# Head 0's copies issued from two queues, and a new order of the first heads' steps

**Profiler page.** One profiled execution on the slowest core, in us unless ns is written; L12 is line 12 of the kernel. 1 busy time (PEld: TensorE's weight loads), 2 busy tenths in 40 slices (PEclk: granted clock), 3 DMA queues, 4 the chain that ended last, 5 costly groups with the idle time before them and its releaser, 6 DMA issues.

```text
span 304.1 us, 5243 instructions; the slowest of 8 cores (300.5 to 304.1 us)
## 1 busy us (share of the span) xinstructions
PE 288.2 (95%) x1762; PEld 258.2 (85%) x1762; DVE 219.2 (72%) x445; ACT 185.0 (61%) x363; POOL 179.4 (59%) x143
## 2 busy tenths in 40 slices
PE   6699996998999999999999999999999999989995
PEld 5578884877888889898988989899889889888995
DVE  4958785567686777877777778777777677576874
ACT  2346668376769575757575757576665666574362
POOL 3501316465554959696969697978889726271100
PEclk9689998699999999999999999999999999999999
DMA  6931249656763535355535344735343434300002
GB/s 152 276 98 38 58 116 186 161 172 139 194 159 81 145 85 122 113 130 181 146 104 127 106 119 127 213 114 128 81 118 89 99 76 98 78 0 3 0 2 69
DMA packets 20746, 34.23 MB, mean 113 GB/s; under 512 B 4592, under 2 KB 8176, under 8 KB 20720
## 3 DMA queue, kind: packets, MB, share of 16 engines
q1 hardware_dynamic: 20720, 33.90, 43.4%
HBM read 13.70 MB, written 0.52 MB: 47 GB/s over the span
## 4 chain that ended last, share of the span: by engine, by line
PE 85%; SPq 4%; DMA 4%; DVE 2%; ACT 2%; issue 2%; ACTq 0%; DVEq 0%
PE pj L772 40%; PE scores L772 18%; PE z_bank L883 16%; PE scores L915 4%; SPq L456 3%; DMA arena<-xk 2%; PE pj L925 2%; DMA raw_qkv<-wqkv 1%; PE scores L851 1%; PE z_bank L868 1%; PE pj L836 1%; ACT probs L606 1%; ACT k_hi L586 1%; PE scores L791 1%; ACT probsT_hi L615 0%
## 5 line engine op out<-in xcount | busy, mean ns | idle before, releaser
L534 POOL TENSOR_TENSOR probsT_lo<-arena,probsT_hi 128x1024 fp32r<-128x1024 f32 (+3 forms) x60 | 92.4, 1575 | 67.5 <-ACT probsT_hi L615 67.5
L606 ACT ACTIVATE probs<-scores,neg_max 128x256 f32<-128x256 f32 (+3 forms) x60 | 47.7, 794 | 40.2 <-DVE neg_max L706 38.9
L706 DVE CUSTOM_DVE_ANT_0 scores<-scores,hidden_keys 128x256 f32<-128x256 f32 (+1 forms) x64 | 53.0, 831 | 25.2 <-PE scores L772 25.2
L715 DVE STREAM_TRANSPOSE probs<-probs 128x256 f32<-128x256 f32 (+3 forms) x60 | 50.4, 841 | 8.8 <-ACT probs L606 8.7
L615 ACT ACTIVATE probsT_hi<-arena 128x1024 fp32r<-128x1024 f32 (+3 forms) x60 | 40.8, 739 | 0.0
L772 PE MATMUL scores<-k_hi,q_hi 128*128 128x512 f32 (+1 forms) x96 | 36.3, 378 | 3.3 <-ACT probs L606 2.0
L594 ACT ACTIVATE v_hi<-pj 128x512 fp32r<-128x512 f32 x32 | 19.1, 597 | 32.6 <-PE pj L772 32.6
L772 PE MATMUL pj<-w_v_hi,xT_hi 128*128 128x256 f32 x128 | 37.5, 293 | 1.3 <-DVE xT_lo L657 1.2
L772 PE MATMUL pj<-xT_hi,w_qk_hi 128*128 128x512 f32 x96 | 38.3, 399 | 0.0
L772 PE MATMUL pj<-xT_lo,w_qk_hi 128*128 128x512 f32 x96 | 37.7, 393 | 0.0
L772 PE MATMUL pj<-xT_hi,w_qk_lo 128*128 128x512 f32 x96 | 37.4, 390 | 0.0
(11 more groups left out here) (109 smaller groups left out, 685.8 us busy)
## 6 DMA issues: line engine op xcount, KB each, us to landing
arena<-probs SPq DMA_DIRECT2D x240, 80.0 KB, 2.1
raw_qkv<-wqkv SPq DMA_DIRECT2D x24, 256.0 KB, 3.7
raw_ff<-w SPq DMA_DIRECT2D x3, 704.0 KB, 5.0
raw_o<-wo SPq DMA_DIRECT2D x8, 256.0 KB, 3.1
raw_ff<-w SPq DMA_DIRECT2D x2, 640.0 KB, 6.9
arena<-xk SPq DMA_DIRECT2D x4, 256.0 KB, 5.5
stream<-xq SPq DMA_DIRECT2D x1, 512.0 KB, 8.8
out<-stream SPq DMA_DIRECT2D x2, 256.0 KB, 2.2
```

The source lines that it names most:

```text
L534: gp.tensor_tensor(turned_probs("lo", r), cells_of(turned[h % 2], r), turned_probs("hi", r).bitcast(f32), ALU.subtract).then_inc(pl_done, 1)
L606: sc.activation(cells_of(probs[h % 2][:, :], i), by_cell(src), ACT.Exp, bias=neg_max[:, h, i:i + 1], scale=-1.0, accum_out=row).then_inc(s ...
L706: ve.tensor_tensor_reduce(out=tile, in0=tile, in1=hidden_keys[:, S - keys_of(i):], scale=1.0, scalar=LARGEST, op0=ALU.add, op1=ALU.min, ac ...
L715: ve.transpose(own, own).then_inc(tr_done, 1)
```

**Timings so far.**

| what | before |
|---|---|
| median of 3 runs | 305.54 us |
| profiled execution | 305.95 us, span 304.1 us on the slowest core |
| PE, PEld busy | 95%, 85% of the span |
| DVE, ACT, POOL busy | 72%, 61%, 59% |
| chain that ended last | PE 85%, SP's queue 4%, DMA 4% |
| transfers | 34.23 MB, copies of probabilities 240 of 80.0 KB, 2.1 us from issue to landing |

**Computes.**

```python
x = x + attention(layernorm(x), W_K, W_Q, W_V, W_O)
x = x + ffn(layernorm(x), w1, w2, w3)
# attention, for each head
k, q, v = einsum('hd,pd->ph', W, ln(x))        # three projections, d=256, h=128
a = softmax(where(causal, q @ k.T, -1e10) / sqrt(128))
out = W_O @ concat_over_heads(a @ v)
# ffn: ternary w, hidden = sigmoid(x @ Q(w1).T) * (x @ Q(w2).T), out = hidden @ Q(w3).T
```

**Patch.** Of head 0's sixteen copies, SP issues the eight of row blocks 0 and 1 and POOL's queue issues the eight of row blocks 2 and 3. POOL's stand behind its split of the second V group and ahead of the splits of the weights that go with head 0, and they wait for the same block turns. They count on a semaphore of their own, which ScalarE waits for beside the old one. Copies of all later heads stay with SP. PE runs five 128x128 matmuls of the identity between the turn of the second input block and the first V projection, with results that nothing reads. The lists are reordered: V(0,1) goes behind QK(0,0), both remaining turns go ahead of it, PH(0,0) goes ahead of QK(2,1) on ScalarE, and in the repeated lists O(-2,1) goes ahead of QK(1,2). VectorE's lists (not shown) follow the same orders.

```diff
--- before.py
+++ after.py
@@ -41,17 +41,18 @@
 HW = Q // HALVES
 LAST = H - 1
 BY_HALF = LAST - 1
+POOL_FROM = 2
 WARM_UP = 10
 
 PE_BEFORE = [
-    ("L", 0, 0), ("L", 1, 0), ("V", 0, 0), ("L", 2, 0), ("V", 0, 1), ("L", 3, 0), ("QK", 0, 0), ("QK", 0, 1), ("QK", 0, 2),
+    ("L", 0, 0), ("L", 1, 0), ("FILL", 0, 5), ("V", 0, 0), ("L", 2, 0), ("L", 3, 0), ("QK", 0, 0), ("V", 0, 1), ("QK", 0, 1), ("QK", 0, 2),
     ("S", 0, 0), ("S", 0, 1), ("V", 0, 2), ("S", 0, 2), ("S", 0, 3), ("V", 0, 3), ("QK", 1, 0), ("QK", 1, 1), ("V", 1, 0),
-    ("V", 1, 1), ("S", 1, 0), ("QK", 1, 2), ("S", 1, 1), ("V", 1, 2), ("S", 1, 2), ("V", 1, 3), ("S", 1, 3), ("QK", 2, 0),
+    ("V", 1, 1), ("S", 1, 0), ("QK", 1, 2), ("S", 1, 1), ("V", 1, 2), ("S", 1, 2), ("S", 1, 3), ("V", 1, 3), ("QK", 2, 0),
     ("QK", 2, 1), ("QK", 2, 2),
 ]
 PE_HEAD = [
     ("S", 0, 0), ("S", 0, 1), ("AV", -2, 0), ("S", 0, 2), ("AV", -2, 1), ("S", 0, 3), ("AV", -2, 2), ("AV", -2, 3), ("V", 0, 0),
-    ("QK", 1, 0), ("O", -2, 0), ("QK", 1, 1), ("QK", 1, 2), ("O", -2, 1), ("V", 0, 1),
+    ("QK", 1, 0), ("O", -2, 0), ("QK", 1, 1), ("O", -2, 1), ("QK", 1, 2), ("V", 0, 1),
 ]
 PE_AFTER = [
     ("S", 15, 0), ("S", 15, 1), ("AV", 13, 0), ("AV", 13, 1), ("S", 15, 2), ("S", 15, 3), ("AV", 13, 2), ("AV", 13, 3),
@@ -63,15 +64,15 @@
     ("DN", 1, 1), ("DN", 1, 2), ("DN", 1, 3), ("DN", 1, 4), ("DN", 1, 5),
 ]
 ACT_BEFORE = [
-    ("W", 0, 0), ("L", 0, 0), ("W", 0, 1), ("L", 1, 0), ("V", 0, 0), ("L", 2, 0), ("L", 3, 0), ("V", 0, 1), ("QK", 0, 0),
-    ("QK", 0, 1), ("QK", 0, 2), ("S", 0, 0), ("S", 0, 1), ("V", 0, 2), ("W", 0, 2), ("S", 0, 2), ("V", 0, 3), ("W", 0, 3),
-    ("QK", 1, 0), ("S", 0, 3), ("QK", 1, 1), ("V", 1, 0), ("W", 0, 4), ("V", 1, 1), ("QK", 1, 2), ("W", 0, 5), ("S", 1, 0),
-    ("S", 1, 1), ("W", 1, 4), ("V", 1, 2), ("S", 1, 2), ("V", 1, 3), ("S", 1, 3), ("QK", 2, 0), ("QK", 2, 1), ("PH", 0, 0),
-    ("QK", 2, 2), ("W", 1, 5), ("PH", 0, 1), ("PH", 0, 2), ("PH", 0, 3),
+    ("W", 0, 0), ("L", 0, 0), ("W", 0, 1), ("L", 1, 0), ("V", 0, 0), ("L", 2, 0), ("L", 3, 0), ("QK", 0, 0), ("V", 0, 1),
+    ("QK", 0, 1), ("QK", 0, 2), ("S", 0, 0), ("S", 0, 1), ("V", 0, 2), ("W", 0, 2), ("S", 0, 2), ("W", 0, 3), ("V", 0, 3),
+    ("S", 0, 3), ("QK", 1, 0), ("QK", 1, 1), ("W", 0, 4), ("V", 1, 0), ("V", 1, 1), ("QK", 1, 2), ("W", 0, 5), ("S", 1, 0),
+    ("S", 1, 1), ("W", 1, 4), ("V", 1, 2), ("S", 1, 2), ("V", 1, 3), ("S", 1, 3), ("QK", 2, 0), ("PH", 0, 0), ("QK", 2, 1),
+    ("W", 1, 5), ("QK", 2, 2), ("PH", 0, 1), ("PH", 0, 2), ("PH", 0, 3),
 ]
 ACT_HEAD = [
-    ("S", 0, 0), ("S", 0, 1), ("W", 0, 4), ("W", 0, 5), ("S", 0, 2), ("S", 0, 3), ("AE", -2, 0), ("V", 0, 0), ("PH", -1, 0),
-    ("QK", 1, 0), ("PH", -1, 1), ("PH", -1, 2), ("PH", -1, 3), ("QK", 1, 1), ("QK", 1, 2), ("V", 0, 1),
+    ("S", 0, 0), ("S", 0, 1), ("W", 0, 4), ("W", 0, 5), ("S", 0, 2), ("S", 0, 3), ("AE", -2, 0), ("V", 0, 0), ("QK", 1, 0),
+    ("PH", -1, 0), ("QK", 1, 1), ("PH", -1, 1), ("PH", -1, 2), ("QK", 1, 2), ("V", 0, 1), ("PH", -1, 3),
 ]
 ACT_AFTER = [
     ("S", 15, 0), ("S", 15, 1), ("S", 15, 2), ("S", 15, 3), ("AE", 13, 0), ("T", 15, 0), ("T", 15, 1), ("PH", 14, 0),
...
@@ -277,7 +278,7 @@
         pj_done, pj_hi, pj_out = (sem(n) for n in ("pj_done", "pj_hi", "pj_out"))
         s_done, s_max, s_exp, s_rec = (sem(n) for n in ("s_done", "s_max", "s_exp", "s_rec"))
         tr_done, ph_done, pl_done, av_done = (sem(n) for n in ("tr_done", "ph_done", "pl_done", "av_done"))
-        moved = [sem(f"moved_{b}") for b in range(2)]
+        moved, moved_by_pool = [sem(f"moved_{b}") for b in range(2)], sem("moved_by_pool")
         z_hi, z_lo = sem("z_hi"), sem("z_lo")
         up_done, sig_done, hid_done, hid_hi, hid_lo, down_done, down_added, out_done = (
             sem(n) for n in ("up_done", "sig_done", "hid_done", "hid_hi", "hid_lo", "down_done", "down_added", "out_done"))
@@ -298,6 +299,9 @@
 
         def s_at(h, j):
             return QT * h + j
+
+        def moves_at(n, b):
+            return 16 * NB * (NB * n - (NB - POOL_FROM if b == 0 else 0))
 
         def ff_at(u, f):
             return FT * u + f
@@ -412,6 +416,11 @@
             n = ff_at(u, f)
             return flat(probsT[name])[rows(f), n * HW:(n + 1) * HW]
 
+
+        def move(eng, t, a, c):
+
+            eng.dma_start(turned[t % 2][c * BLK:(c + 1) * BLK, a * ROW:(a + 1) * ROW],
+                          probs[t % 2][a * BLK:(a + 1) * BLK, c * ROW:(c + 1) * ROW]).then_inc(moved[t % 2] if a < POOL_FROM or t > 0 else moved_by_pool, 16)
 
         @block.sync
         def _(sp):
@@ -451,10 +460,9 @@
                 wait(sp, pl_done, QT * (t - 1))
                 if t == 0:
                     sp.wait_ge(ln_turned, XN)
-                for a in range(NB):
+                for a in range(NB if t > 0 else POOL_FROM):
                     for c in range(NB):
-                        sp.dma_start(turned[t % 2][c * BLK:(c + 1) * BLK, a * ROW:(a + 1) * ROW],
-                                     probs[t % 2][a * BLK:(a + 1) * BLK, c * ROW:(c + 1) * ROW]).then_inc(moved[t % 2], 16)
+                        move(sp, t, a, c)
                 for part, g in W_FIRST[-1:] * (t == 0) + [w_step(t, i) for i in range(2)]:
                     if g + 1 < NG:
 
@@ -541,6 +549,11 @@
                 norm_scale(n)
             for key in W_FIRST[1:]:
                 split(key)
+            pool.wait_ge(tr_done, s_at(0, QT))
+            pool.wait_ge(ln_turned, XN)
+            for a in range(POOL_FROM, NB):
+                for c in range(NB):
+                    move(pool, 0, a, c)
             for t in range(H):
                 for n in range(QT * (t > 0)):
                     turned_lo(t - 1, n)
@@ -595,7 +608,9 @@
                 elif kind == "S":
                     if i == 0 and h >= 2:
 
-                        act.wait_ge(moved[h % 2], 16 * NB * NB * (h // 2))
+                        act.wait_ge(moved[h % 2], moves_at(h // 2, h % 2))
+                        if h == 2:
+                            act.wait_ge(moved_by_pool, 16 * NB * (NB - POOL_FROM))
                     act.wait_ge(s_max, s_at(h, i) + 1)
                     row = row_sum[:, h, i:i + 1]
                     src = scores[i % 2][:, 0:keys_of(i)]
@@ -608,7 +623,9 @@
                 elif kind == "PH":
                     r = tile_of(h, i)
                     if i == 0:
-                        act.wait_ge(moved[h % 2], 16 * NB * NB * (h // 2 + 1))
+                        act.wait_ge(moved[h % 2], moves_at(h // 2 + 1, h % 2))
+                        if h == 0:
+                            act.wait_ge(moved_by_pool, 16 * NB * (NB - POOL_FROM))
                         if h > 0:
 
                             act.wait_ge(av_done, AV_AT["AV", h - 1, QT - 1] + 1)
@@ -790,6 +807,9 @@
                             at = t * LW + b * P
                             last = te.transpose(ln_bank(h)[:, at:at + P], normed[:, ln_blocks(h)[b], t * P:(t + 1) * P], ident[:, :])
                     last.then_inc(ln_turned, 1)
+                elif kind == "FILL":
+                    for _ in range(i):
+                        te.matmul(pj_ring[-1][:, 0:P], ident[:, :], ident[:, :], start=True, stop=True)
                 elif kind == "QK":
                     if h == 0 and i < 2:
                         pe.wait_ge(ln_lo, XN // 2 if i == 0 else XN)
```

More of the change, by code:

```diff
@@ L93 @@
     ("S", 0, 0), ("V", -1, 1), ("S", 0, 1), ("TR", 0, 0), ("S", 0, 2), ("TR", 0, 1), ("S", 0, 3), ("TR", 0, 2), ("TR", 0, 3),
-    ("AE", -2, 0), ("V", 0, 0), ("QK", 1, 0), ("O", -2, 0), ("QK", 1, 1), ("QK", 1, 2), ("R", 0, 0), ("O", -2, 1),
+    ("AE", -2, 0), ("V", 0, 0), ("R", 0, 0), ("QK", 1, 0), ("O", -2, 0), ("QK", 1, 1), ("O", -2, 1), ("QK", 1, 2),
 ]
```

**After the run.** The kernel now needs 1.5% less time.

| what | before | after |
|---|---|---|
| median | 305.23 us (4 runs) | 301.36 us (4 runs) |
| ratio after to before | | 0.9853, 95% interval 0.9823 to 0.9884 |
| profiled execution | 305.95 us, span 304.1 | 302.18 us, span 300.4 |

The kernel is 1.5% faster. One of the four executions after took 331.26 us with one die at a granted clock of 0.81 to 0.87; it counts in the median of 301.36 us, and the ratio leaves it out and rests on the other three, of 300.1, 300.54 and 302.18 us.

The account below looks back on a forecast made before the run. PE was taken to bound the kernel, 95% busy. Hole and low clock (up to 4.7 us) and start (0.5 us) gave 5.2 us, of which 3.5 was kept: 305.5 - 3.5 = 302.0 us, range 299.0 to 305.3.

Parts of the forecast that it names:

- a hole in PE's work near 50 us: From 45 to 51 us PE works 3.90 of 6.00 us and loses 2.1 us; this should mostly go.
- The failed step: SP's queue: with eight copies left, the V weights land at about 44 us and ScalarE no longer waits.
- The low clock's price: In the 6 us behind the hole, granted clock 0.51 with 5.32 us busy costs another 2.6 us.
- The start: Clock 0.50 from 12 to 15 us: five identity matmuls bring the rise some 1 us sooner, worth about 0.5 us.
- POOL's issues: On POOL's queue, eight issues at 1 us each end its split near 43 us, which may cost 0.3 to 1 us.
- The bad case: POOL issues of 2 us or more: PE waits about 7 us, low clock again, about 308 us; slower 0.13.

**Why the prediction was right in its time and wrong in its cause.**

**Direction and size: right.** 302.0 us was forecast in a range of 299.0 to 305.3, and 301.36 us was measured (ratio 0.9853). The places of the gain, a hole in PE's work near 50 us and the low clock behind it, were right too. The hole shrank: the first AV comes 25.88 us after head 0's first score instead of 27.45. The clock held: on the core that set the time, PE's granted clock from 51 to 57 us went from 0.51 to 1.00.

**The failed step: what opened the hole.** The prediction said that SP's queue did: it issues the third group's V weights behind head 0's sixteen copies, ScalarE waits for them, and its exponentials and its high parts of head 0 stand behind that wait. With eight copies moved to POOL's queue the hole was to close. The runs do not bear this out. With all sixteen copies back on SP and the new orders kept, the kernel took 300.55 us (0.9873 of before, 0.9851 to 0.9894), a gain of the size of the whole change's (0.9853, 0.9823 to 0.9884). With eight copies on POOL's queue and the old orders it took 303.81 us against 304.34 (0.9977). With the V weights issued ahead of the sixteen copies it took 304.26 us (0.9992, no difference), though ScalarE then took them without a wait on core 4. There were two misreadings. The first high part of head 0 stands ahead of the V weights in ScalarE's list (46.15 us against 48.90 on the slowest core), and the first product of head 0's probabilities with V (the first AV) waits for nothing later than the low part that POOL makes from it. And the 4.16 us of weight transfer stood in the chain of one core, where ScalarE waited 1.20 us for it; on three of the eight cores it did not wait at all, and the hole was there all the same (PE busy 4.19 to 4.20 of 6.00 us from 45 to 51 us).

**The main cause: the order of the steps.** The new lists of the first two heads alone gave 302.45 us (0.9938 of before), those of the repeated heads alone 303.64 us (0.9971); together that is 0.9% of the 1.5%, and no kernel assigns the rest. In the first, PE makes head 1's last score tile ahead of its last V, so ScalarE no longer waits 1.29 us for that tile's maximum, and ScalarE takes head 0's first high part ahead of head 2's q. That high part starts 22.1 us after the first score instead of 23.7, and the first AV follows with it. With a smaller hole PE's clock stays at the higher level: before, five of the eight cores had a granted clock below 1.00 (0.51 to 0.94 in a stretch) between 45 and 57 us, after none has. Over all profiled executions, none of 32 cores had a low clock there in the four kernels with the new lists of the first two heads, and 26 of 48 had in the six without them (two of these six have only two of the moves, with 6 of 16). The stretch from the first AV to the feed-forward, 229.58 to 233.32 us by core before, takes 229.25 to 229.32 us after, of which about 1.0 us comes from the repeated heads' order (230.32 us in the median core with the first heads' lists alone, 229.28 with both).

**What the copies have to do with it.** The earlier high part needs the copies landed earlier as well. The new lists see to that themselves: VectorE does the block turns ahead of head 1's projections, and they end 9.62 us after the first score instead of 11.07. POOL's queue is another way to the same end, and beside the first no gain of it can be told apart. Two small kernels show this: with only the score tile and the high part moved, SP's copies came last, ScalarE waited 1.12 us for them, and the kernel took 304.03 us (0.9980); with POOL's eight issues added it took 302.16 us (0.9929). The Trainium skill, "DMA: Bandwidth & Descriptors", section "Issuing engines are not separate DMA queues", says that transfers started by different engines share the same 16 DMA engines, and that several issuers save only the time of issuing. By that rule, the second queue is worth what SP's issue chain holds up, and these runs agree: 0.5% where the copies came last (0.9980 to 0.9929), and nothing that can be told apart beside the new orders (0.9873 without it, 0.9853 with it, intervals that overlap).

**The low clock's price: a little undersized.** The prediction put it at 2.6 us, from the stretch that ends at 57 us. On that core the low clock lasted until 57.9 us, and by the same working it cost 3.1 us. By cores of the kernel before it cost 0 to 3.1 us, and the chip's time goes by the core that paid most. The slowest core lost 0.6 us more in waits. Against that, a part of the hole stayed: PE is still idle 0.8 us from 45 to 51 us, and 0.9 us in the six behind it, where it was idle 2.1 and 0.7 us before.

**The start: not decided.** The identity matmuls were to bring 0.5 us, which is 0.16%. Without them the kernel took 300.85 us (0.9891, 0.9867 to 0.9916, against 0.9853 with them), a difference within the intervals. They did raise the clock: its mean over 5 to 22 us was 0.80 on 47 of 64 cores in the eight profiled kernels without them, and 0.90 or more on fifteen of sixteen in the two with them. But the chip's time goes by its latest core. In the profiled execution of the whole change that one stayed at 0.80, and its first score came at 24.14 us against 22.97 on the latest core before; one execution does not show that the change caused it.

**POOL's issues: oversized.** The prediction allowed 1 us for each and a cost of 0.3 to 1 us in a late weight split. They took 0.52 us each (4.18 us for eight), and the split behind them ended at 39.59 us, 4 us before head 2's projection, which needs it, started at 43.98. The bad case beside it, at 2 us an issue, was also summed wrongly: 7 us more than 305.5, less the old hole of 2.1 and with the low clock kept, is 310.4 us and not 308. No run came near it.

**How much was luck.** The time came out right because the hole and the clock behind it were the right places, and because the reordered lists, which the prediction gave no part in closing the hole, closed most of it. That is luck as far as the cause goes: the step that the prediction counted on, eight copies on POOL's queue with the old orders, took 303.81 us and lies in the same range. A time in its range proves no cause.

**What to carry to other kernels.**

When a chain of waits ends in a late transfer, look at the same wait on another core before pricing it: what differs by a microsecond between cores of the same program is not likely to be what opens a hole that all of them have. Here three cores did not wait for the transfer and had the hole. Ask of each step ahead of the hole what would hold it next if this wait were gone; here an engine's order and the landing of a transfer stood within 0.2 us of each other (the last copy landed at 44.30 + 2.07 = 46.37 us on core 3, and ScalarE was free at 46.3), and changing either alone was worth about 0.2%. A hole of about 2 us in TensorE's work can cost more in the low clock behind it than in itself: the same hole cost nothing in clock on three cores and 3.1 us on two, and it is the slowest core's that counts.

**What the runs showed of the hardware.**

Issuing a copy of 80 KB took 0.52 us on POOL's queue (496 ns in the median, 754 at most) against 0.59 in the median on SP's, and POOL did no other work in those 4.18 us. From issue to landing the eight took 3.2 us in the median, where SP's over the whole kernel took 2.1. In the stretch from 30 to 50 us, where both queues issue, SP's own took 3.0:

```profile
arena<-probs SPq DMA_DIRECT2D x12, 80.0 KB, 3.0
...
arena<-probs POOLq DMA_DIRECT2D x8, 80.0 KB, 3.2
```

So most of the difference goes with the stretch, not with the queue. The Trainium skill, "DMA: Bandwidth & Descriptors", section "Specifications", gives about 1 us to the first byte for a transfer that GpSimd issues and about 0.6 us for one from the sync or scalar engine; the 0.2 us seen here points the same way and is smaller.

The identity matmuls did not stand where the wait was. On core 0 they ran from 8.28 us, right behind the turn of the input (the trace counts two entries for each of the five), and PE was idle for 2.27 us behind them. The granted clock of that core was 1.00 from 9 to 12 us, then 0.73 from 12 to 15 and 0.50 from 15 to 18 us, a stretch in which PE waited again for the normed input:

```profile
8.28 1.28 PE L812 MATMUL pj<-ident 128*128 128x128 f32 x10
11.83 0.39 PE L789 MATMUL pj<-w_v_hi,xT_hi 128*128 128x256 f32 x1 [2.27 <-DVE xT_lo L674]
...
15.89 1.11 PE L808 MATMUL scores<-ident,arena 128*128 128x128 f32 x4 [1.27 <-DVE arena L704]
16.66 0.78 PE L789 MATMUL pj<-xT_hi,w_qk_hi 128*128 128x512 f32 x1
```

Core 4, where the same input came sooner, had the clock at 1.00 in every stretch from 5 to 22 us. That the landing of each core's input decides what is left of the low clock at the start is likely from these two cores; no kernel here tested it alone.
